# State-space loop: one of three channel blocks summed over its states by TensorE instead of VectorE

## The edit

The third block's products with q get a buffer of their own (each block has one now), and for all images but the last the sum over its states is made by 16 float32 products with the identity, which add up in 38 columns of a bank. They stand behind the third block of the next image in TensorE's order. ScalarE copies the sums out. The warm-up product is made before the second block alone, and those after the loop go to another bank.

```diff
+SUM_AT = CI * P + STATE
...
                 self.weighed = [c(P, SEQ * STATE) for _ in range(2)]
+                self.weighed.append(self.tmp.rearrange("p c n -> p (c n)")[:, 0:SEQ * STATE])
+                self.image_sum, self.image_in = cnt("k2_sum", 1), cnt("k2_in", 1)
...
                         pool.wait_ge(scanned.sem, scanned.done(n))
-                        if n >= 2:
-                            pool.wait_ge(reduced.sem, reduced.done(n - 2))
+                        if n >= CI and c < CI - 1:
+                            pool.wait_ge(reduced.sem, reduced.done((CI - 1) * (img - 1) + c))
+                        elif n >= CI:
+                            pool.wait_ge(self.image_sum.sem, self.image_sum.done(img - 1))
...
+                def sum_image(img):
+                    wait("weighed", CI * img + CI - 1)
+                    for s in range(STATE):
+                        last = nc.tensor.matmul(bank[:, 7, SUM_AT:SUM_AT + SEQ], ident, self.weighed[CI - 1].rearrange("p (t n) -> p t n", n=STATE)[:, :, s],
+                                                start=(s == 0), stop=(s == STATE - 1))
+                    last.then_inc(self.image_sum.sem, 1)
...
                         wait("scanned", n - 2)
-                        warm(SSM_WARMED[3], 2 * (n % 2))
+                        if c == 1:
+                            warm(SSM_WARMED[3], 2 * (n % 2))
                         drive(n, b)
                         expand(n, b)
+                    if c == CI - 1 and img:
+                        wait("lists_in", min(img + 1, GI - 1))
+                        sum_image(img - 1)
                     if c == 0 and img + 1 < GI:
...
                         wait("lists_in", img)
+                        if img >= 2:
+                            pe.wait_ge(self.image_in.sem, self.image_in.done(img - 2))
                         turn_w(img + 1)
                         inc(turn_keys(img + 1), "lists_turned")
-                warm(SSM_WARMED[2], 7)
+                warm(SSM_WARMED[2], 6)
...
+                    if c == CI - 1 and img:
+                        act.wait_ge(self.image_sum.sem, self.image_sum.done(img - 1))
+                        A(self.acc[:, c, (img - 1) * SEQ:img * SEQ], bank[:, 7, SUM_AT:SUM_AT + SEQ], ACT.Copy).then_inc(self.image_in.sem, 1)
...
                 def reduce(n):
                     img, c = divmod(n, CI)
+                    if c == CI - 1 and img + 1 < GI:
+                        return
                     wait("weighed", n)
...
-                wait("reduced", CI * GI - 1)
+                wait("reduced", (CI - 1) * GI)
+                dve.wait_ge(self.image_in.sem, self.image_in.done(GI - 2))
```

More of the change, by code:

```diff
@@ L2250, in pool @@
                         pool.wait_ge(scanned.sem, scanned.done(n))
-                        if n >= 2:
-                            pool.wait_ge(reduced.sem, reduced.done(n - 2))
+                        if n >= CI and c < CI - 1:
+                            pool.wait_ge(reduced.sem, reduced.done((CI - 1) * (img - 1) + c))
+                        elif n >= CI:
+                            pool.wait_ge(self.image_sum.sem, self.image_sum.done(img - 1))
                         st = self.state[n % STATES].rearrange("p (n t) -> p n t", t=SEQ)
-                        nc.gpsimd.tensor_tensor(self.weighed[n % 2].rearrange("p (t n) -> p n t", n=STATE), st, self.qb[:, :, img * SEQ:(img + 1) * SEQ], ALU.mult).then_inc(weighed.sem, 1)
+                        nc.gpsimd.tensor_tensor(self.weighed[c].rearrange("p (t n) -> p n t", n=STATE), st, self.qb[:, :, img * SEQ:(img + 1) * SEQ], ALU.mult).then_inc(weighed.sem, 1)
             def pe(self, pe):
@@ L2599, in reduce @@
                     img, c = divmod(n, CI)
+                    if c == CI - 1 and img + 1 < GI:
+                        return
                     wait("weighed", n)
-                    inc(V.tensor_reduce(self.acc[:, c, img * SEQ:(img + 1) * SEQ], self.weighed[n % 2].rearrange("p (t n) -> p t n", n=STATE), AX_X, ALU.add), "reduced")
+                    inc(V.tensor_reduce(self.acc[:, c, img * SEQ:(img + 1) * SEQ], self.weighed[c].rearrange("p (t n) -> p t n", n=STATE), AX_X, ALU.add), "reduced")
                 dve.wait_ge(first_driven, 1)
```

## The computation

```python
dt_t = sigmoid(dt_t + dt_head_b)
dt_t = dt_t / (1.0 + dt_t * sum(k_t * k_t))
dA = 1.0 - dt_t[:, :, None] * (k_t * k_t)[:, None, :]
G = (dt_t * x_t)[:, :, None] * k_t[:, None, :]
v = BETA * v + ALPHA * _newton_schulz(G, NS_STEPS)
h = dA * h + v
y_t = einsum('bdn,bn->bd', h, q_t) + D * x_t
...
y = y * silu(z)
return einsum('bld,od->blo', y, out_proj_w)
```

## Baseline

| | |
|---|---|
| median of 3 runs | 622.35 us |
| profiled execution | 625.62 us (span of its slowest core 623.8 us) |
| cores' spans, granted clocks | 614.1 to 623.8 us, 0.878 to 0.916 |
| the loop | scans start from 301.5 to 358.5 us, last reduction 361.50 us |
| length of an image | GpSimd's builds (L2240) start at 322.55, 329.62, 336.47 and 343.54 us |
| busy, 342 to 362 us | PE 14.92, DVE 18.82, ACT 10.09, POOL 14.60 us |

### One profiled run, no edit

One profiled execution on the slowest core, in us unless ns is written; L12 is line 12 of the kernel. 1 busy time (PEld: TensorE's weight loads), 2 busy tenths in 40 slices (PEclk: granted clock), 3 DMA queues, 4 the chain that ended last, 5 costly groups with the idle time before them and its releaser, 6 DMA issues.

```text
span 623.8 us, 9037 instructions; the slowest of 8 cores (614.1 to 623.8 us)
## 1 busy us (share of the span) xinstructions
PE 522.1 (84%) x3271; PEld 407.6 (65%) x3271; DVE 442.1 (71%) x809; ACT 334.3 (54%) x697; POOL 122.6 (20%) x151
## 2 busy tenths in 40 slices
PE   3736589277989999999686688997999999999996
PEld 2313277134659999756465444995578757699996
DVE  2377965655777998747699966676666348699874
ACT  1566664435456776467466511654344374676760
POOL 0000000021420000127277722001363134000000
PEclk9955699678999999995667798999999999988888
DMA  8999999899500444400000000695000000025000
GB/s 265 335 347 338 342 343 339 317 323 337 173 2 11 176 171 178 176 1 1 1 0 1 1 0 1 188 323 198 1 3 2 2 1 1 1 88 179 1 1 15
DMA packets 9421, 80.80 MB, mean 130 GB/s; under 512 B 1281, under 2 KB 1826, under 8 KB 2466
## 3 DMA queue, kind: packets, MB, share of 16 engines
q1 hardware_dynamic: 9378, 80.23, 38.0%
HBM read 80.00 MB, written 0.23 MB: 129 GB/s over the span
## 4 chain that ended last, share of the span: by engine, by line
PE 58%; DVE 22%; DMA 5%; ACT 4%; issue 4%; POOL 3%; DVEq 1%; PEldq 1%; ACTq 0%; SPq 0%; POOLq 0%; PEld 0%
PE bank L1670 11%; PE bank L1617 10%; PE bank L311 5%; DMA slot<-in_wte 4%; PE bank L1297 3%; DVE wte_parts L491 3%; DVE arena L2613 3%; PE bank L734 2%; PE bank L1937 2%; PE bank L1933 1%; PE bank L1948 1%; PE bank L376 1%; PE bank L419 1%; PE bank L1285 1%; PE bank L700 1%
## 5 line engine op out<-in xcount | busy, mean ns | idle before, releaser
L311 PE MATMUL bank<-resident 128*128 128x512 bf16 (+1 forms) x306 | 82.1, 403 | 26.8 <-POOL rounded L2240 10.6
L1670 PE MATMUL bank<-split_mem 128*128 128x304 f32 x480 | 78.1, 315 | 2.2 <-DVE split_mem L1786 1.2
L1617 PE MATMUL bank<-split_mem 128*128 128x304 f32 x480 | 77.9, 313 | 0.0
L1670 PEld LDWEIGHTS bank<-split_mem 128*128 128x128 f32 x480 | 72.8, 203 | 4.0 <-issue 2.3
L1617 PEld LDWEIGHTS bank<-split_mem 128*128 128x128 f32 x480 | 72.4, 200 | 1.1 <-issue 1.0
L311 PEld LDWEIGHTS bank<-resident 128*128 128x128 bf16 x306 | 29.7, 104 | 63.8 <-issue 20.3
L463 ACT ACTIVATE slot<-slot 128x896 f32<-128x896 f32 x45 | 42.1, 938 | 12.8 <-DMA slot<-in_wte 12.7
L1786 DVE TENSOR_TENSOR split_mem<-wide,split_mem 128x608 fp32r<-128x608 f32 x48 | 37.9, 790 | 12.2 <-ACT split_mem L1712 11.6
L491 DVE TENSOR_REDUCE wte_parts<-slot 128x3 f32<-128x2688 f32 x12 | 35.3, 2950 | 14.9 <-DMA slot<-in_wte 14.9
L2254 POOL TENSOR_TENSOR arena<-arena 128x608 f32<-128x608 f32 x24 | 35.7, 1487 | 25.1 <-DVE arena L2601 15.8
L2613 DVE TENSOR_TENSOR_SCAN arena<-arena,bank 128x304 f32<-128x304 f32 x48 | 35.0, 771 | 4.5 <-ACT arena L2491 2.3
(11 more groups left out here) (391 smaller groups left out, 1156.8 us busy)
## 6 DMA issues: line engine op xcount, KB each, us to landing
slot<-in_wte SPq DMA_DIRECT2D x27, 1344.0 KB, 16.5
slot<-in_experts SPq DMA_DIRECT2D x24, 1344.0 KB, 7.8
late<-in_late SPq DMA_DIRECT2D x1, 3360.0 KB, 26.3
late<-in_wo SPq DMA_DIRECT2D x1, 1728.0 KB, 16.2
slot<-in_wte SPq DMA_DIRECT2D x3, 448.0 KB, 9.6
rest<-in_rest SPq DMA_DIRECT2D x1, 1281.0 KB, 12.2
arena<-in_patches SPq DMA_DIRECT2D x1, 912.0 KB
arena<-in_w_emb SPq DMA_DIRECT2D x1, 576.0 KB
```

The costliest lines, as they stand in the source:

```text
L311: nc.tensor.matmul(bank[:, b, first:], constants[:, 0:P], constants[:, first:], start=True, stop=True)
L1617: last = nc.tensor.matmul(bank[:, n % 4, 0:TOKENS], r32(w), r32(x), start=(i == 0), stop=(i == len(pairs) - 1))
L1670: last = nc.tensor.matmul(bank[:, y, 0:TOKENS], r32(w2[:, f, own:own + P]), r32(x), start=(e == 0 and f == 0 and i in (0, 3)), stop=(e == ...
```

## Forecast, written ahead of the run

The prediction took VectorE to pace the image loop, with the new sums overfilling TensorE's idle time. It added 7 us for sums at full clock and 7 us for some at half clock: 622 + 14 = 636 us, range 618 to 668.

## Measured

Change in run time: +4.2%.

The changed kernel takes 647.42 us (median of 6 runs, 643.96 to 649.88) against 621.28 us for the kernel before (6 runs): ratio 1.0417, 95% interval 1.039 to 1.0444, some 26 us slower.

A forecast was written before the change was run, and what follows sets the result against it.

The forecast's parts named there:

- VectorE sets the pace and can give back at most 5.3 us: Image loop: VectorE is busy 7.00 of 7.00 us; seven reductions fewer save at most 5.3 us, under 1%.
- A float32 product is two instructions, 32 for an image: New sums on TensorE: 16 products are 32 instructions, 4.2 us an image at full clock, 8.5 at half.
- TensorE's idle time is smaller than the sum, so an image takes 8 us at full clock: Image loop: 3.4 us idle plus 0.8 from warm-up products can't hide the sum; 8 us instead of 7, 7 us more.
- the idle time before the second and third block, which the prediction ruled out: TensorE in the loop: this idle time can't take the sum, which stands ahead of the next image's first block.
- One or two sums at half clock, 7 us: Image loop: one or two of seven sums meet the half clock, some 4 us extra each, 7 us more.
- The way to a gain: Image loop: full clock, 0.10 us an instruction, a 3.2 us sum fits; most of VectorE's 5 us gained, 618 us.
- The forecast of 14 us: Whole kernel: 14 us added to 622, giving 636 us; slower by over 2% had chance 0.55.
- The range up to 668 us: Whole kernel: range 618 to 668 us; the bad tail is half clock throughout, 14 us an image, near 670.

## Looking back

### Why the prediction was right in its direction and half of its size

The main cause of the 26 us is the length of the new sums on TensorE, 32 float32 instructions for each of seven images, and the half clock that part of them ran at. On the slowest cores TensorE had no idle time left (busy for 34.95 of 35 us on core 7, at a mean granted clock of 0.60), and an image with its sum at 1.2 GHz (0.50) lasted 11.9 us instead of 7.0. The loop grew by 18.8 us on core 7, and its end by 5.8. With eight of the 16 products the kernel's time is level with the one before (ratio 1.0029), with all 16 in bfloat16 too (1.0041, a sum takes 1.3 us instead of 3.67 to 6.88); with all 16 in float32 it is 1.0417. The warm-up products that were dropped bear on how many cores pay the higher price: with them put back the loops of the eight cores were 62.2 to 62.7 us long, where they had been 59.4 to 75.6; cut from the kernel before without any sum, they change nothing (0.9998).

Point by point:

- **VectorE sets the pace and can give back at most 5.3 us: the bound held, but next to nothing of it came.** With one product of 16 left the loop lasted 55.9 us against 56.5. The third buffer and the dropped wait let GpSimd's product start ahead of VectorE's build of the squares (the squared keys of the next image, spread over the columns), and the build took 1.45 us instead of 0.84; times seven that is 4.3 us of the 5.3. That the gain hung on this clash alone is not shown: with a wait that kept the two apart the build took 0.78 us and the loop still 55.0 to 56.4.
- **A float32 product is two instructions, 32 for an image: right.** The trace has 224 for seven images. The price, estimated at 0.13 us at full clock and 4.2 us for a sum, measured 3.67 / 32 = 0.11; at half clock 8.5 us were expected and 6.88 measured. The estimates for a sum were too high, by 14 and 24%.
- **TensorE's idle time is smaller than the sum, so an image takes 8 us at full clock: this step failed.** It measured 7.14 us. TensorE's idle time of 3.4 us and the 0.8 us of two dropped warm-up products are together more than 3.67 us (and as much as the 4.2 that the prediction had for the sum), and the idle time before the second and third block, which the prediction ruled out, could be used after all: the sum delays the first block, and VectorE then finds the drives of the second and third ready, so it runs their scans in one piece (four halves in 2.81 us on core 2).
- **One or two sums at half clock, 7 us: the term that was mis-sized most.** The metric is the slowest of eight cores. On core 7 three sums ran wholly at half clock (6.88 us), and the other four took 3.77 to 4.76. Its loop was 75.3 us, against 59.5 on a core where the clock rose early and 56.5 before. Of the 18.8 us, 1 us is what seven images at full clock add (7 x 0.14); the other 17.8 stand in place of the 7. The estimate was made for a typical core, it counted the sum alone where all of TensorE's work ran slower, and it treated the dropped warm-up products only as time saved, 0.8 us an image, when they also cost clock.
- **Nothing was counted behind the loop, and 5.8 us arose there.** The last sum held the buffer that the last image's product with q needs (GpSimd waited 4.74 us), and the projection stood behind 20 warm-up products issued after the sum. From the last scan to the projection were 4.9 us before, 4.6 to 5.2 with one product of 16, 7.5 to 8.7 with eight and 9.2 to 11.8 with all. Another 3.0 us came later, in a stretch of 10.2 us at half clock that was there with one product too; its cause stays open.
- **The way to a gain**, an instruction at 0.10 us in an idle time that holds it with the clock full throughout, came close within the loop of the best cores (0.11 us, 7.14 us an image), yet even there the kernel lost: 626.6 us against 614.1 on core 2. Of these 12.5 us 2.9 are in the loop, 6.2 from the last scan to the projection and 3.4 behind it; the last sum was at half clock on this core as well.

The forecast of 14 us was thus the sum of one term too large (7 for the full clock, where seven times 0.14 is 1), one too small (7 for the half clock, where the slowest core lost 17.8) and two missing (5.8 and 3.0 behind the loop). That it has the right sign and half the size is in part luck: the first error made up for some of the others. The range up to 668 us held 647.42 because it left room for the clock.

That the new waits, the third buffer or the order of the work lengthen the loop by themselves is ruled out by the run with one product of 16, which keeps them all and has loops of 55.7 to 55.9 us. What makes the clock rise early on core 2 and not on core 7 isn't settled. The Trainium skill says in "TensorE: Matmul & The Clock Gate", section "What's actually happening", that the throttled state is the default and that activity releases it. The traces agree as far as the warm-up products go: with one ahead of every block instead of one per image core 3 had a mean clock of 0.94 from 320 to 355 us, in the changed kernel 0.65. But they also show an engine whose rows are busy for 7.00 of 7.00 us (336 to 343 us on core 7) at 0.50 throughout, so a row marked busy was no promise of the full clock.

### What to carry to other kernels

Before giving work to an engine with idle time, hold it against that idle time at the lower clock and on the worst core. Here half a sum (1.9 us at full clock, 3.47 at half) left the loop at 55.4 to 58.0 us, a whole one (3.67 and 6.88) brought it to 59.4 to 75.6, and the slowest of eight cores is the one that counts. A sum by small float32 products is dear by its instructions and weight loads (0.11 us each at full clock, 0.21 at half, for 38 columns), not by its columns. Look at the end of the loop too, where the last piece of the added work has nothing to hide behind (5.8 us). Before taking work from the pacing engine, look at what a dropped wait will let run beside it: here the other engine's product moved onto a build, which cost VectorE 4.3 of the 5.3 us saved, and a wait that kept them apart won nothing back.

### What the runs showed that was not expected

- TensorE's granted clock stayed at 0.50 in a stretch that was busy throughout (7.00 of 7.00 us), and fifteen more products of 512 bfloat16 columns made the longest loop 13 us shorter, 75.6 to 62.7 us.
- VectorE's and GpSimd's operations with two tensor inputs in the on-chip memory took turns rather than sharing: VectorE's build lasted 1.51 us beside GpSimd's product, 0.65 of it after that product's end, and 0.78 alone, in runs with one of the 16 products; the scans, with one input in a bank, took 763 to 772 ns on the mean on every core of every run. The Trainium skill, "SBUF — State Buffer", section "🔬 SBUF: two separate sides", calls the pair of ports that the two share "an **exclusive lock**, not a bandwidth split": whichever starts first keeps it for its whole instruction. The trace agrees, in both directions.
- GpSimd took 2952 ns to write 608 columns of products in bfloat16 with a stride of 16 elements, and 1448 to write them in float32.
- A weight load of 128x128 took 122 ns on the mean in bfloat16 (the clock moving between both levels) and 189 to 338 in float32. The Trainium skill, "TensorE: Matmul & The Clock Gate", section "Weight-path perf modes — Fast Weight Load (FWL) and DoubleRow", has the faster load for 128 weights of any type but FP32, which agrees.
